# Delta's rows, B and C of a two-way Mamba block from products in column groups of 32, in one fused fp32 kernel

### What does this kernel compute?

```python
xc = conv_b + sum((xp[:, k:k + L, :] * conv_w[:, k] for k in range(dc)))
xc = jax.nn.silu(xc)
dbl = xc @ xproj_w.T                      # 512 -> 16 + 16 + 16
dt, Bm, Cm = (dbl[..., :r], dbl[..., r:r + n], dbl[..., r + n:])
delta = jax.nn.softplus(dt @ dt_w.T + dt_b)
dA = jnp.exp(delta[..., None] * A)
dBu = delta[..., None] * Bm[:, :, None, :] * xc[..., None]
...
h = da * h + dbu
```

### Which lines change?

The projection's weights are laid out as 32 columns for delta (16, then 16 of zeros) and 32 for B and C. For each of the two, `chunk_sums` writes the products of the four chunks beside each other, chunk c to partitions 32c to 32c+31, without adding them. ScalarE copies the delta parts with a bias column that is one at row 16 and zero elsewhere; `dt_product` contracts all 128 rows against weights laid out to match, which adds the chunks and the bias. VectorE copies the B and C parts, and `bc` contracts them with four stacked identities, which adds the chunks and turns the result. `turn_dt` and the clearing of `dtT` fall away. The orders of TensorE, ScalarE, GpSimd and VectorE and the PSUM banks change with it. `dtw` is loaded with 128 rows instead of 17; `yst` and `gex` take other memory.

```diff
-            def xp(d, c):
+            def chunk_sums(slot, d, o):
+                for lo_, hi_ in ((0, 512), (512, L * B)):
+                    for c in range(DC):
+                        mm = pe.matmul(ps[32 * c:32 * c + 32, slot * 1024 + lo_:slot * 1024 + hi_], xpw[:, d, c, o:o + 32],
+                                       xcT[:, d, c, lo_:hi_], start=True, stop=True)
+                mm.then_inc(parts_ready, 1)
+
+            def dt_rows(d):
+                chunk_sums(DT_SLOT[d], d, 0)
+
+            def bc_rows(d):
+                chunk_sums(BC_SLOT[d], d, 32)
+
+            def bc(d):
+                pe.wait_ge(acc_ready, BC_COPIED[d])
                 for t in range(L):
-                    mm = pe.matmul(bank(BC_BANK[d], t * NX, (t + 1) * NX), xcT[:, d, c, t * B:(t + 1) * B], xpw[:, d, c, :],
-                                   start=(c == 0 and t == 0), stop=(c == DC - 1), skip_group_check=True)
...
+                    mm = pe.matmul(bank(BC_BANK[d], t * NX, (t + 1) * NX), bcT[:, d, t * B:(t + 1) * B],
+                                   col("fold", 0, NX), start=True, stop=True)
+                mm.then_inc(bc_ready, 1)
...
-            for n in range(4, 6):
+            for n in range(4, 7):
                 pe.wait_ge(acc_ready, n - 3)
                 xi(n)
...
+            pe.wait_ge(xc_ready, DC)
+            pe.wait_ge(acc_ready, convolved(4))
+            bc_rows(0)
             xi(7)
...
+            pe.wait_ge(acc_ready, convolved(5))
+            dt_rows(0)
+            bc(0)
+            pe.wait_ge(acc_ready, convolved(6))
             dt_product(0)
             dt_product(1)
+            pe.wait_ge(xc_ready, 2 * DC)
+            dt_rows(1)
+            pe.wait_ge(bct_ready, 1)
+            bc_rows(1)
             dt_product(2)
...
+            dt_product(3)
+            dt_product(4)
+            bc(1)
...
             def copy_dt(d):
-                act.wait_ge(dtt_ready, d + 1)
-                act.activation(dtT[0:R, d, :], wide(DTT_SLOT[d], 0, L * B, R), ACT.Copy).then_inc(dtT_ready, 1)
+                act.wait_ge(parts_ready, 2 if d == 0 else 3)
+                act.activation(dtT[:, d, :], wide(DT_SLOT[d], 0, L * B), ACT.Identity,
+                               bias=ident[:, R:R + 1]).then_inc(dtT_ready, 1)
...
+            conv_begin(7)
+            conv_end(6)
+            copy_dt(0)
             copy_bc(0)
             b_high(0)
-            conv_begin(7)
-            act.wait_ge(cleared, 3)
-            copy_dt(0)
-            conv_end(6)
-            b_middle(0)
             conv_end(7)
             exponential_of(0)
+            exponential_of(1)
+            copy_dt(1)
+            b_middle(0)
+            exponential_of(2)
+            exponential_of(3)
+            exponential_of(4)
             copy_bc(1)
             b_high(1)
-            exponential_of(1)
-            copy_dt(1)
-            exponential_of(2)
-            copy_cd(0)
-            exponential_of(3)
-            exponential_of(4)
             for n in range(5):
                 logarithm(n)
...
+            def bc_copied(d):
+                dve.wait_ge(parts_ready, 1 if d == 0 else 4)
+                dve.tensor_copy(bcT[:, d, :], wide(BC_SLOT[d], 0, L * B)).then_inc(acc_ready, 1)
```

More of the change, by code:

```diff
@@ L31 @@
 DC = DI // P
-NX = R + 2 * NS
+NX = 2 * NS
+NW = 32 + NX
 GB = P // NS
@@ L43 @@
                   ("gkv_b", 2), ("ln_g", 2), ("ln_b", 2), ("cls", 2), ("cb0", 4), ("cb1", 4), ("cw0", 16),
-                  ("cw1", 16), ("D0", 4), ("D1", 4)]:
+                  ("cw1", 16), ("D0", 4), ("D1", 4), ("fold", NX)]:
     VC[_name] = _n
@@ L96, in tower @@
         inw = sb("inw", [P, 2, CH, 2 * DI])
-        xpw = sb("xpw", [P, 2, DC, NX])
-        dtw = sb("dtw", [33, 2, DI])
+        xpw = sb("xpw", [P, 2, DC, NW])
+        dtw = sb("dtw", [P, 2, DI])
         expA = sb("expA", [P, 2, DI])
@@ L172, in tower @@
         gmx = sb("gmx", [P, H], ctx=tok)
-        gex = sb("gex", [P, W4, H], ctx=tok)
+        gex = ex[:, 0:W4, :]
         s_vec, s_wall, s_proj, s_late = sem("s_vec"), sem("s_wall"), sem("s_proj"), sem("s_late")
@@ L219, in tower @@
         EARLY = [(d, 0) for d in range(2)]
-        LATE = 16 * (2 * (2 + GB) + 1 + 4)
+        LATE = 16 * (2 * (3 + GB) + 1)
         def load_conv_tile(eng, k):
@@ L266, in token_sync @@
             sp.dma_start(gatew[:, :, :], a["gate_wT"].rearrange("(h p) n -> p h n", p=P)).then_inc(s_late, 16)
-            sp.wait_ge(s_const, 5)
             for d in range(2):
-                sp.dma_start(dtw[0:R, d], a["dt_wT"][d]).then_inc(s_late, 16)
-                sp.dma_start(dtw[32:33, d], a["dt_b"][d]).then_inc(s_late, 16)
+                sp.dma_start(dtw[:, d], a["dt_wT"][d]).then_inc(s_late, 16)
             sp.wait_ge(s_late, LATE)
@@ L279, in token_gpsimd @@
                                pattern=[[-1, P]], channel_multiplier=1).then_inc(s_const, 1)
-            pool.memset(dtw[:, :, :], 0.0).then_inc(s_const, 1)
-            pool.wait_ge(s_const, 5)
+            pool.wait_ge(s_const, 4)
             for j in range(NG):
@@ L286, in token_gpsimd @@
                                    ALU.add).then_inc(s_const, 1)
-                pool.wait_ge(s_const, 6 + j)
+                pool.wait_ge(s_const, 5 + j)
             pool.wait_ge(s_vec, 32)
@@ L925, in tower @@
         acc = sb("acc", [P, 2, L * B], ctx=pre)
-        margin4 = sb("margin4", [P, 2 * L * B], ctx=pre)
-        dtT = sb("dtT", [33, 2, L * B], ctx=pre)
+        bcT = sb("bcT", [P, 2, L * B], ctx=pre)
+        dtT = sb("dtT", [P, 2, L * B], ctx=pre)
         brest = sb("brest", [P, 2, L, NS], ctx=pre)
@@ L957, in tower @@
         hb = sb("hb", [P, 2, 2, DI], ctx=scn)
-        yst = sb("yst", [P, 2, DI], ctx=scn)
         ylast = inw[:, 0, 0, :].rearrange("p (k n) -> p k n", k=2)
@@ L961, in tower @@
         kst = inw[:, 1, 0, 0:DI]
+        yst = inw[:, 1, 1, :].rearrange("p (k n) -> p k n", k=2)
         cleared, late_gate = sem("cleared"), sem("late_gate")
@@ L964, in tower @@
         xi_ready, acc_begun, acc_ready, xc_ready = sem("xi_ready"), sem("acc_begun"), sem("acc_ready"), sem("xc_ready")
-        dtt_ready, dtT_ready = sem("dtt_ready"), sem("dtT_ready")
+        parts_ready, dtT_ready = sem("parts_ready"), sem("dtT_ready")
         bc_ready, bct_ready = sem("bc_ready"), sem("bct_ready")
@@ L995, in tower @@
         res_top = res[:, :, :, :].bitcast(BF16).rearrange("p q k (n two) -> p q k n two", two=2)[:, :, :, :, 1]
-        XI_SLOT = [0, 1, 2, 3, 0, 1, 3, 0]
-        DP_BANK = [4, 6, 7, 5, 4, 5, 4, 5, 4, 5]
-        BC_BANK, DTT_SLOT = [4, 5], [1, 0]
+        XI_SLOT = [0, 1, 2, 3, 0, 1, 2, 3]
+        DP_BANK = [4, 5, 3, 6, 7, 5, 4, 5, 4, 5]
+        BC_BANK, DT_SLOT, BC_SLOT = [0, 2], [1, 3], [0, 0]
+        BC_COPIED = [7, 10]
         ZS = [8, 3, 1, 7, 2, 4, 5, 6]
@@ L1003, in tower, with convolved @@
         XI_AT = [1024 * slot + (NE * B if n < DC else 0) for n, slot in enumerate(XI_SLOT)]
-        CD_SLOT = [1, 3]
+        CD_SLOT = [3, 3]
         def token(s_, d):
             return s_ if d == 0 else L - 1 - s_
+        def convolved(n):
+            return n + 1 + (1 if n >= DC + 2 else 0)
         def wide(slot, lo=0, hi=1024, p=P):
@@ L1038, in z @@
                 mm.then_inc(z_ready, 1)
-            def xp(d, c):
-                for t in range(L):
-                    mm = pe.matmul(bank(BC_BANK[d], t * NX, (t + 1) * NX), xcT[:, d, c, t * B:(t + 1) * B], xpw[:, d, c, :],
-                                   start=(c == 0 and t == 0), stop=(c == DC - 1), skip_group_check=True)
[L1044 to L1051, removed]
+            def chunk_sums(slot, d, o):
[10 more added lines that the diff above has]
+                pe.wait_ge(acc_ready, BC_COPIED[d])
+                for t in range(L):
+                    mm = pe.matmul(bank(BC_BANK[d], t * NX, (t + 1) * NX), bcT[:, d, t * B:(t + 1) * B],
+                                   col("fold", 0, NX), start=True, stop=True)
+                mm.then_inc(bc_ready, 1)
             def spread_c(d):
@@ L1079, in prepare_tensor @@
                 xi(n)
-            for n in range(4, 6):
+            for n in range(4, 7):
                 pe.wait_ge(acc_ready, n - 3)
                 xi(n)
[L1083 to L1092, removed]
-            xi(7)
[L1094 to L1099, removed]
+            pe.wait_ge(xc_ready, DC)
+            pe.wait_ge(acc_ready, convolved(4))
+            bc_rows(0)
+            xi(7)
+            pe.wait_ge(acc_ready, convolved(5))
+            dt_rows(0)
+            bc(0)
+            pe.wait_ge(acc_ready, convolved(6))
             dt_product(0)
-            pe.wait_ge(acc_ready, 7)
             dt_product(1)
+            pe.wait_ge(xc_ready, 2 * DC)
+            dt_rows(1)
+            pe.wait_ge(bct_ready, 1)
+            bc_rows(1)
             dt_product(2)
[L1104 to L1107, removed]
-            spread_c(0)
[L1109 to L1116, removed]
+            dt_product(3)
```

(50 more changed lines are left out.)

### Where does the old version spend its time?

How to read it: one execution, slowest core, us unless ns; L and a number is a source line. 1 busy time by engine, 2 the same in 40 slices (tenths; PEclk the granted TensorE clock), 3 DMA queues, 4 the chain that set the end, 5 groups by cost and what they waited for, 6 DMA issues and landing times.

```text
span 499.7 us, 6908 instructions
## 1 busy us (share of the span) xinstructions
PE 452.8 (91%) x1823; PEld 228.5 (46%) x1823; DVE 372.4 (75%) x710; ACT 239.0 (48%) x422; POOL 168.7 (34%) x164
## 2 busy tenths in 40 slices
PE   8999999999999999999969738898889889799997
PEld 3554655655554466576535402221222222285654
DVE  0257576666567668664999967999999999888756
ACT  1143322213221423465978845888888888431100
POOL 6001000100101021424430014998989898331000
PEclk9999999999999999995799957999999999899999
DMA  7992039100000000402035762656555754520000
GB/s 204 344 314 79 1 115 302 34 1 0 0 2 0 0 1 0 135 25 79 1 103 166 197 174 80 172 149 196 161 157 154 201 175 137 149 76 12 10 12 21
DMA packets 36344, 51.75 MB, mean 104 GB/s; under 512 B 5922, under 2 KB 26926, under 8 KB 36320
## 3 DMA queue, kind: packets, MB, share of 16 engines
q1 hardware_dynamic: 34736, 49.86, 34.3%
q10 hardware_dynamic: 1584, 1.59, 1.1%
HBM read 34.59 MB, written 16.52 MB: 102 GB/s over the span
## 4 chain that ended last, share of the span: by engine, by line
PE 66%; DVE 10%; SPq 7%; DMA 6%; issue 6%; ACT 3%; POOL 1%; DVEq 0%; POOLq 0%
PE ps L330 14%; PE ps L402 12%; PE ps L2094 7%; PE ps L1739 4%; PE ps L2061 4%; DMA brows<-bparts 3%; PE ps L1029 3%; PE ps L1692 3%; PE ps L1042 2%; PE ps L1705 2%; PE ps L1074 2%; DMA area<-in_xT 2%; PE ps L1714 2%; SPq L1553 2%; PE ps L351 2%
## 5 line engine op out<-in xcount | busy, mean ns | idle before, releaser
L1885 POOL TENSOR_TENSOR gb<-da,hb 128x512 f32<-128x512 f32 x62 | 77.8, 1277 | 60.0 <-ACT da L1805 55.0
L1805 ACT ACTIVATE da<-da 128x512 f32<-128x512 f32 x128 | 79.1, 631 | 24.5 <-DVE da L1916 20.0
L1916 DVE TENSOR_TENSOR da<-ps,expA 128x512 f32<-128x512 f32 x128 | 84.1, 687 | 7.2 <-PE ps L1692 6.4
L330 PE MATMUL ps<-area,convw 128*128 128x384 f32 (+1 forms) x220 | 73.4, 486 | 0.8 <-DMA area<-in_xT 0.8
L402 PE MATMUL ps<-wall,peT 128*128 128x512 f32 x144 | 67.8, 593 | 0.0
L1692 PE MATMUL ps<-drows,selb 96*128 96x512 bf16 x128 | 48.4, 400 | 11.7 <-DVE da L1916 5.1
L330 PEld LDWEIGHTS ps<-area,convw 128*128 128x128 f32 (+1 forms) x220 | 41.2, 190 | 28.6 <-DMA area<-in_xT 1.4
L1705 PE MATMUL ps<-urows,brows 96*128 96x512 bf16 x96 | 35.2, 397 | 14.0 <-DVE gb L1923 7.7
L590 ACT ACTIVATE kvs<-ps 128x512 f32<-128x512 f32 x36 | 21.5, 598 | 52.5 <-PE ps L402 52.5
L582 ACT ACTIVATE peT<-ps 128x384 f32<-128x384 f32 x24 | 11.8, 492 | 65.3 <-PE ps L330 58.9
L1692 PEld LDWEIGHTS ps<-drows,selb 96*128 96x128 bf16 x128 | 11.3, 98 | 61.6 <-DVE da L1916 50.3
(11 more groups left out here) (249 smaller groups left out, 779.1 us busy)
## 6 DMA issues: line engine op xcount, KB each, us to landing
area<-in_xT SPq DMA_DIRECT2D x11, 768.0 KB
yscr<-yst SPq DMA_DIRECT2D x28, 208.0 KB
brows<-bparts SPq DMA_DIRECT2D x16, 240.0 KB, 2.9
drows<-dparts SPq DMA_DIRECT2D x14, 192.0 KB, 2.9
uparts<-pt SPq DMA_DIRECT2D x18, 128.0 KB, 2.4
dparts<-pt SPq DMA_DIRECT2D x18, 128.0 KB, 2.4
urows<-uparts SPq DMA_DIRECT2D x15, 144.0 KB, 2.8
inw<-in_in_wT SPq DMA_DIRECT2D x2, 1024.0 KB
```

The source lines that it names most:

```text
L330: mm = pe.matmul(bank(T_EMB + j % 2, 0, EN), convw[0:n, k, h * P:(h + 1) * P], xbuf[0:n, q, k, c * EN:(c + 1) * EN], start=(k == 0), stop= ...
L1805: act.activation(da_at(q, j), da_at(q, j), ACT.Exp, scale=-1.0).then_inc(da_ready, 1)
L1885: pool.tensor_tensor(gb_at(q, j), da_at(q, j), state, ALU.mult).then_inc({2: m2_done, 3: m3_done, 4: m4_done}[s_], 1)
L1916: dve.tensor_tensor(da_at(q, j), bank(j % 2), expA[:, j % 2, :], ALU.mult).then_inc(e_free, 1)
```

### How fast was the old version?

| | |
|---|---|
| median of 3 runs | 501.58 us (498.63 to 502.29) |
| profiled execution, its own time | 501.53 us |
| its span | 499.7 us |
| TensorE busy | 452.8 us (91%) |
| VectorE busy | 372.4 us (75%) |
| ScalarE busy | 239.0 us (48%) |
| GpSimd busy | 168.7 us (34%) |
| mean granted TensorE clock | 0.962 |

### Faster or slower?

Run time went down by 0.77%.

The changed kernel took 496.56 us (median of 8 runs, 495.8 to 497.71), the kernel before 499.78 us in 8 runs beside it: a ratio of 0.9923, 95% interval 0.9899 to 0.9947. The medians lie 3.2 us apart; by the ratio the change saves about 3.9 us. The profiled execution took 495.8 us, the shortest of its eight; that of before, at 501.53 us, was one of its longer ones, so the two spans, 499.7 and 494.0 us, differ by more (5.7 us) than the medians.

A forecast was written before the change was run, and what follows sets the result against it. TensorE's one-at-a-time handover was taken to bound 204 to 245 us, then VectorE. The first step size, 3.5 (half clock) to 8 us (full) sooner, gave about 5.5 us, carried to the end: 496.3 us, range 492.5 to 500.

The forecast's parts named there:

- The cost of the new products: Projection sums and folds on TensorE: four column groups run together, about 1.3 us per 640-column sum, about 1.1 us per fold.
- The clock: TensorE, 230 to 240 us: nothing seen stops the fall to 0.50; first step size near 237 us full, 241.5 half clock.
- Carried to the end: After the first step size: the gain of about 5.5 us stays, because VectorE, the stores and the scan follow unchanged.
- VectorE needs about 9 us from the first exponential: First exponential to first step size: VectorE takes about 9 us; two 640-column copies fall into its idle time.
- Faster by over 1%: Whole kernel: the case that the time falls by over 1%, chance 0.53, against 0.40 within 1% and 0.07 slower.

### Why was the prediction right in time and wrong in its account?

The main cause of the outcome: delta no longer waits for the projection's contraction, copy, transposes and second copy, so the first step size comes 7.1 us sooner (237.89 instead of 244.97 us); of this 3.9 us is lost again by the third `u`, an item's step size times its input. VectorE stands 2.62 us for that `u`, and the passes ahead of it take 1.3 us more in sum, beside a busy GpSimd. The wait starts with the second direction's C, which the change puts last on GpSimd: it is ready at 245.48 instead of 237.76 us. TensorE's granted clock, back at 0.50 from 244 us, adds to it: what stands on TensorE between C and that `u` took 4.07 us, against about 2.3 us for the same rows at 1.00 in the kernel before. What is left at the third and fourth `u`, 3.2 us, is also the distance of the medians (3.9 us by the ratio, 0.9923).

With C put ahead of B on GpSimd again, the fourth `u` came at 252.17 instead of 255.13 us, 3.0 of the 3.9 us, and the kernel took 493.89 us instead of 496.56 (ratio 0.989, 0.9824 to 0.9956, which overlaps that of the change). In that execution the clock also held longer, at 1.00 until 243 us. But in the changed kernel with 20 of the old narrow records added as dead work it held until 242 us, and there, with C behind B, C was ready at 245.35 us and the time was 496.08 us: the order on GpSimd holds C without the clock. TensorE's new order holds it too. GpSimd starts the second direction's C only after TensorE's transposes of the first one's, which ended at 241.32 us instead of 235.19; with C ahead of B, GpSimd stood 6.61 us for them.

That the order of the exponentials alone does not bring the 7.1 us is shown by the kernel before with that order, where the first step size stayed at 245.03 us (ratio 1.0017). That most of it does not hang on TensorE's speed behind the second delta product is shown by the changed kernel with that work issued twice: the fifth delta product ended 4.2 us later, and the first step size was still 6.0 us sooner than before. The new products in the old order were not run.

- **The cost of the new products** was forecast at 1.3 us for each set of sums and 1.1 us for a fold; they took 1.21 to 1.28 and 1.20 to 1.30 us. Right: the four column groups run together. The eight products of one set have 2560 columns in 1.21 us, the four of an input product 1280 columns in 2.36 us, a rate 3.9 times as high. The Trainium skill, "TensorE: Matmul & The Clock Gate", section "Why this matters for your kernels", says that small products whose outputs lie at PSUM partitions 32j to 32j+31 take separate column groups and run concurrently; this trace agrees.
- **The clock.** The forecast put the first step size between 237 us at full clock and 241.5 at half clock, weighted to the lower gain, as it saw nothing that stops the clock from falling. That step failed: the granted clock was 1.00 (the 2.4 GHz level) until 236 us, and the step size came at 237.89. In the kernel before, and in the two others with its products, the clock fell to 0.50 (1.2 GHz) near 228 us; in the changed kernel, and in the four others with its products, it held at least until 235 us. Why is open. TensorE was busy without a gap from 214 us to the fall in the kernel before, but equally from 220 to 240 us at a clock of 1.00 in the changed kernel with its late work issued twice, and 20 of the old narrow records put back did not bring the clock down.
- **"Carried to the end"** failed. This step of the forecast took what follows VectorE as unchanged and did not follow GpSimd, whose order the change alters too. C was ready at 245.48 instead of 237.76 us, TensorE held its transposes ahead of the products that the third `u` needs, and VectorE stood for 2.62 us. With those products put ahead of the C transposes the wait only moved to the fourth `u` (255.13 us again, 495.83 us in all), as the next gate product waits for ScalarE's copy of the same C, and then took 3.68 us at a clock of 0.50. With TensorE's late work issued twice C was ready at 248.66 us and the third `u` stood at 252.97 us, where it was before the change: 499.35 us, ratio 0.9981. So in these runs the end follows C, and the time of TensorE and GpSimd on the way to C is what counts.
- **"VectorE needs about 9 us from the first exponential"** was mis-sized: it took 11.6 us (226.26 to 237.89). A copy of 640 columns (0.81 us) fell into that chain and not, as forecast, into idle time; and two passes took 2.63 us while GpSimd spread B. With GpSimd resting there, in two other runs, they took 1.28 us.
- **The order of the exponentials** earned nothing by itself: in the kernel before with that order, which also moved the transposes of C back, VectorE stood 6.07 us for the fourth exponential, and the time was 501.77 us, ratio 1.0017. In that old form TensorE's time counts: with one chunk's products left out (2.2 us at the half clock) the first step size came 2.6 us sooner, and the ratio was 0.9955.

So the forecast of 496.3 us met 496.56 by luck. The gain was forecast at about 5.5 us; the start of the step sizes moved by more, 7.1 us, and about half of it was kept, so that 3.2 us (medians) to 3.9 us (ratio) came. The time was met all the same because the forecast counted from 501.58 us, the median of three runs of the kernel before, and eight runs of it gave 499.78. Faster by over 1%, which was given the largest chance (0.53), did not come.

Left open: why the clock held to 236 us and fell again at 244, how much of the 7.1 us it brought, and why the two traces lie 3.5 us apart at the scan's first state products and 5.7 us at the end. Of the last, 2.5 us is that the profiled execution of before took 1.75 us more than its median, and that of the change 0.76 us less.

### What carries over to other kernels?

When a change brings one product of a stage forward, list every other input that the next engine waits for, and follow the engines whose order the diff also changes, busy or not: here 3.9 of 7.1 us were lost behind GpSimd, busy for 34% of the span, and part of that to TensorE's half clock. Compare the two traces at three or four milestones in a row; where the difference shrinks from one to the next, the gain is lost between these two. A wait that moves by one item when its first victim is put ahead belongs to the common source, so mend the source.

### What did the runs show of the hardware that was not expected?

VectorE and GpSimd held each other up. VectorE's `du<-rc,ez` took 1.91 us from 239.21 us and `res<-du` 1.89 us from 241.04, while GpSimd multiplied by its mask; the same operations take 0.68 to 0.69 us where GpSimd rests, and GpSimd's own `blo` took 1.85 us beside them, 1.40 us for the first direction in the kernel before. GpSimd's `bmi`, running from 239.16 us, kept its 1.40 us beside the first of them. VectorE's `du<-du,ps`, which reads one input from PSUM, stayed at 0.67 to 0.69 us. The Trainium skill, "SBUF — State Buffer", section "Who interferes with whom", says that a VectorE instruction with two SBUF inputs contends with a GpSimd instruction that reads SBUF; the trace agrees.

TensorE's granted clock differed over the same stretch, 0.50 from 230 to 240 us before and 0.85 after, with less TensorE work in the second case (6.76 us busy instead of 9.22). It also differed between kernels with the same new products: with C ahead of B on GpSimd it was 1.00 until 243 us, in the change until 236.
